# A graph layer with a mixture of experts: five stage buffers for the expert weights, and the second weights' low halves on GpSimd

### Which function is being tuned?

```
n = layernorm(x)                                   # x: 1250 nodes x 512
m = (n @ W_gcn)[src] * edge_weight[:, None]        # 41250 edges, sorted by dst; 512 -> 128
h = segment_sum(m, dst) + b_gcn
x = x + h @ W_fc.T + b_fc                          # 128 -> 512
n = layernorm(x)
probs = softmax(n @ Wr)                            # 8 experts
w, idx = top_k(probs, 2)                           # gates g: zero for the six others
x = x + sum over experts e of g[:, e] * (gelu(n @ W1[e]) @ W2[e])   # 512 -> 256 -> 512
```

### What does the change do?

Stage buffers go from two to five. The slots' rows, their transposes and the expert outputs now lie in the stage's memory. For W2, ScalarE first scales the staged weights by 256 in place, then copies them to the float16 high half; GpSimd subtracts that from the scaled weights for the low half, between its one-hot targets. W1 keeps its VectorE subtraction. The last projections and routing steps move: some earlier among the units, the rest in among the first expert tiles. Standard deviations and scales are taken for two node tiles at a time. GpSimd waits for all low halves before the first gather.

```diff
-FC_AFTER = [18, 20, 28, 30, 36, 38, 44, 46]
-LOGITS_AFTER = [3 * e + 5 for e in SUM_ENDS[:3]]
+FC_AFTER = [18, 20, 28, 30, 33, 35, 44, 46]
+LOGITS_AFTER = [3 * e + 3 for e in SUM_ENDS[:3]]
 STATS_AFTER = [v // 2 + 3 for v in FC_AFTER[:6]]
-SCALE_AFTER = [b + 1 for b in STATS_AFTER]
+STATS_AFTER[4:] = [19, 20]
+SCALE_AFTER = [STATS_AFTER[1] + 3, STATS_AFTER[3] + 3, STATS_AFTER[5] + 2]
+STD_AT = [2 * STATS_AFTER[1] + 1, 2 * STATS_AFTER[3] + 1, 2 * STATS_AFTER[5] + 1]
+NORM_AT = [2 * b for b in SCALE_AFTER]
+STAGES = 5
-        stage = sb("stage", [P, 2, KD * FFN])
+        stage = sb("stage", [P, STAGES, KD * FFN])
+        stage_flat = stage[:, :, :].rearrange("p b d -> p (b d)")
-        xt_in = sb("xt_in", [P, SB, DIM])
-        xT_h = sb("xT_h", [P, SB, 2, KD, P], F16)
+        xt_in, xT_h, y_sb = (stage_flat[:, i * SB * DIM:(i + 1) * SB * DIM] for i in range(3))
...
# SyncE: loads of the halves
-                if n >= 2:
-                    sp.wait_ge(s_split, n - 1)
+                if n >= STAGES:
+                    sp.wait_ge(s_split[(n - STAGES) % 2], (n - STAGES) // 2 + 1)
...
# GpSimd
-            for g in range(ALL_GROUPS):
+            def target(g):
                 if g >= 2:
                     pool.wait_ge(s_comb, g - 1)
                 pool.tensor_scalar(one_dst[:, g % 2, :], iota, dval[:, g:g + 1], None, ALU.is_equal).then_inc(s_odst, 1)
+            def split_low(n):
+                pool.wait_ge(s_whi, n + 1)
+                dest = w2_h[:, n // 2, :, :, :].rearrange("p s k f -> p s (k f)")
+                pool.tensor_tensor(dest[:, 1, :], stage[:, n % STAGES, :], dest[:, 0, :], ALU.subtract).then_inc(s_split[1], 1)
+            target(0)
+            target(1)
+            for v in range(UNITS):
+                for g in range(2, ALL_GROUPS):
+                    if v == 3 * g - 2:
+                        target(g)
+                if v - 1 in HIGH_AFTER and HIGH_AFTER.index(v - 1) % 2:
+                    split_low(HIGH_AFTER.index(v - 1))
...
             pool.wait_ge(s_node, 1)
+            pool.wait_ge(s_split[0], EXPERTS)
+            pool.wait_ge(s_split[1], EXPERTS)
             for m in range(EARLY_TILES):
                 fill_slots(m)
...
# ScalarE, split_high
-                act.activation(dest[:, 0, :], stage[:, n % 2, :], ACT.Copy, scale=WS).then_inc(s_whi, 1)
+                if n % 2 == 0:
+                    act.activation(dest[:, 0, :], stage[:, n % STAGES, :], ACT.Copy, scale=WS).then_inc(s_whi, 1)
+                else:
+                    act.activation(stage[:, n % STAGES, :], stage[:, n % STAGES, :], ACT.Copy, scale=WS).then_inc(s_scaled, 1)
+                    act.wait_ge(s_scaled, n // 2 + 1)
+                    act.activation(dest[:, 0, :], stage[:, n % STAGES, :], ACT.Copy).then_inc(s_whi, 1)
...
# VectorE, in the loop over batches
-                if b in LOW_AFTER:
+                if b in LOW_AFTER and LOW_AFTER.index(b) % 2 == 0:
                     split_low(LOW_AFTER.index(b))
-                if b == BATCHES - 3:
+                if b == 20:
                     numbers(0)
+                if b == 21:
                     slots(0)
-                if b == BATCHES - 2:
                     operands(0)
-            node_stats(6)
-            nodes(0)
+                if b == BATCHES - 1:
+                    nodes(0)
+                    experts_of(0)
             add_sum(4)
...
# TensorE, in the loop over units
-                if v == 40:
+                if v == 37:
                     positions(0)
-                if v == UNITS - 1:
+                if v == 43:
                     list_nodes(0)
-            aggregate(ALL_GROUPS - 1)
-            logits(3)
-            project(8)
-            combine(ALL_GROUPS - 1)
-            logits(4)
-            project(9)
# TensorE, in slot_tiles, behind turn(i) and up(i - 1)
+                    if i == 0:
+                        aggregate(ALL_GROUPS - 1)
+                        logits(3)
+                        project(8)
                     if i == 1:
+                        combine(ALL_GROUPS - 1)
+                        logits(4)
+                        project(9)
+                    if i == 3:
                         positions(1)
-                    if i == 4:
-                        list_nodes(1)
                     if i >= a + 2:
                         down(i - 2, experts.pop(i - 2))
+                    if i == 5:
+                        list_nodes(1)
```

More of the change, by code:

```diff
@@ L96 @@
 LG_AFTER = [copied_after(v) - 1 for v in LOGITS_AFTER]
+assert LG_AFTER[2] == 18
 assert max(SUM_AFTER + LG_AFTER) < BATCHES
@@ L285, in gnn_moe_kernel @@
         SB = 3
-        xt_in = sb("xt_in", [P, SB, DIM])
-        xT_h = sb("xT_h", [P, SB, 2, KD, P], F16)
+        assert STAGES * KD * FFN >= 3 * SB * DIM
+        xt_in, xT_h, y_sb = (stage_flat[:, i * SB * DIM:(i + 1) * SB * DIM] for i in range(3))
+        xt_in, y_sb = (a.rearrange("p (s d) -> p s d", s=SB) for a in (xt_in, y_sb))
+        xT_h = xT_h.bitcast(F16).rearrange("p (s h k n) -> p s h k n", s=SB, h=2, k=KD)
         adj_flat = adj[:, :, :, :].rearrange("p a b s -> p (a b s)")
@@ L310, in gnn_moe_kernel @@
         assert len(y_second) == TILES
-        y_sb = stage[:, :, :].rearrange("p b (a d) -> p (b a) d", d=DIM)
         ident = cst[:, C_ID:C_ID + P]
@@ L336, in gnn_moe_kernel @@
         s_clear = sem("aggregate_cleared")
-        s_stage = [sem("stage_in0"), sem("stage_in1")]
-        s_split = sem("expert_weights_split")
+        s_stage = [sem(f"stage_in{i}") for i in range(STAGES)]
+        s_split = [sem("up_weights_split"), sem("down_weights_split")]
         s_whi = sem("expert_weights_high")
+        s_scaled = sem("down_weights_scaled")
         dv = sem("vector_step")
@@ L453, in _ @@
                 e = n // 2
-                if n >= 2:
-                    sp.wait_ge(s_split, n - 1)
+                if n >= STAGES:
+                    sp.wait_ge(s_split[(n - STAGES) % 2], (n - STAGES) // 2 + 1)
                 w = w1[e].rearrange("(k p) f -> p k f", p=P) if n % 2 == 0 else w2[e].rearrange("(k p) d -> p k d", p=P)
-                sp.dma_start(stage[:, n % 2, :].rearrange("p (k f) -> p k f", k=KD if n % 2 == 0 else KF), w)\
-                  .then_inc(s_stage[n % 2], 16)
+                sp.dma_start(stage[:, n % STAGES, :].rearrange("p (k f) -> p k f", k=KD if n % 2 == 0 else KF), w)\
+                  .then_inc(s_stage[n % STAGES], 16)
             for t in range(TILES):
@@ L513, in _ @@
                                accum_op=ALU.add).then_inc(s_xb, 16)
-            pool.wait_ge(s_dval, 1)
-            for g in range(ALL_GROUPS):
+            def target(g):
                 if g >= 2:
@@ L519, in _ @@
                 pool.tensor_scalar(one_dst[:, g % 2, :], iota, dval[:, g:g + 1], None, ALU.is_equal).then_inc(s_odst, 1)
+            def split_low(n):
+                pool.wait_ge(s_whi, n + 1)
+                dest = w2_h[:, n // 2, :, :, :].rearrange("p s k f -> p s (k f)")
+                pool.tensor_tensor(dest[:, 1, :], stage[:, n % STAGES, :], dest[:, 0, :], ALU.subtract).then_inc(s_split[1], 1)
+            pool.wait_ge(s_dval, 1)
+            target(0)
[6 more added lines that the diff above has]
+                    split_low(HIGH_AFTER.index(v - 1))
             def fill_slots(m):
@@ L603, in split_high @@
             def split_high(n):
-                act.wait_ge(s_stage[n % 2], 16 * (n // 2 + 1))
+                act.wait_ge(s_stage[n % STAGES], 16 * (n // STAGES + 1))
                 dest = (w1_h if n % 2 == 0 else w2_h)[:, n // 2, :, :, :].rearrange("p s k f -> p s (k f)")
-                act.activation(dest[:, 0, :], stage[:, n % 2, :], ACT.Copy, scale=WS).then_inc(s_whi, 1)
+                if n % 2 == 0:
[4 more added lines that the diff above has]
+                    act.activation(dest[:, 0, :], stage[:, n % STAGES, :], ACT.Copy).then_inc(s_whi, 1)
             def copy_xg(t):
@@ L676, in copy_agg, with node_std @@
                 act.activation(part_h[0:m, :], AGG[0:m, 0:HID], ACT.Copy).then_inc(s_agg, 1)
-            def node_std(t):
-                act.wait_ge(s_mv, 3 + t + 1)
-                act.activation(std[:, t:t + 1], mv[:, t, 1:2], ACT.Sqrt, bias=eps).then_inc(s_std, 1)
+            def node_std(i):
+                act.wait_ge(s_mv, 3 + 2 * i + 2)
+                act.activation(std[:, 2 * i:2 * i + 2], mv[:, 2 * i:2 * i + 2, 1], ACT.Sqrt, bias=eps).then_inc(s_std, 1)
             def node_norm(t):
-                act.wait_ge(s_rstd, 3 + t + 1)
+                act.wait_ge(s_rstd, 3 + t // 2 + 1)
                 act.activation(xn[:, t, :], xs[:, t, :], ACT.Identity, bias=nmr[:, t:t + 1],
@@ L697, in _ @@
                     act.activation(wfcT[:, :], FC_OF[0][:, :], ACT.Copy).then_inc(s_wfcT, 1)
[L698 to L702, removed]
+                for i in range(3):
+                    if v == STD_AT[i]:
+                        node_std(i)
+                    if v == NORM_AT[i]:
```

(62 more changed lines are left out.)

### Where does the old version spend its time?

One profiled execution on the slowest core, in us unless ns is written; L12 is line 12 of the kernel. 1 busy time (PEld: TensorE's weight loads), 2 busy tenths in 40 slices (PEclk: granted clock), 3 DMA queues, 4 the chain that ended last, 5 costly groups with the idle time before them and its releaser, 6 DMA issues.

```text
span 266.5 us, 5241 instructions
## 1 busy us (share of the span) xinstructions
PE 210.7 (79%) x1831; PEld 174.8 (66%) x1831; DVE 174.6 (66%) x388; ACT 116.2 (44%) x242; POOL 73.5 (28%) x79
## 2 busy tenths in 40 slices
PE   0588889999999769691959948999799999998200
PEld 0588779999899569671947625767575777775000
DVE  1497894798993896349997768962346375356224
ACT  3166554446464164322321626343566555554000
POOL 3123370331230300000100232221323752553260
PEclk9999967899999959777797985899999999999955
DMA  6997592232450231202600372325444798786664
GB/s 201 311 268 140 89 142 81 79 107 73 141 158 0 79 115 51 77 0 79 231 8 2 125 229 80 121 87 194 118 160 157 218 292 259 243 263 196 241 184 137
DMA packets 22458, 38.21 MB, mean 143 GB/s; under 512 B 3238, under 2 KB 9324, under 8 KB 22432
## 3 DMA queue, kind: packets, MB, share of 16 engines
q1 hardware_dynamic: 15328, 21.61, 23.9%
q0 software_dynamic: 4960, 14.04, 20.9%
q10 hardware_dynamic: 2144, 2.20, 2.9%
HBM read 26.37 MB, written 11.47 MB: 142 GB/s over the span
## 4 chain that ended last, share of the span: by engine, by line
PE 52%; DVE 21%; ACT 9%; DMA 8%; issue 6%; POOL 1%; ACTq 1%; POOLq 0%; DVEq 0%
PE bank L1376 13%; PE bank L1496 9%; PE bank L1519 9%; PE bank L1349 8%; PE bank L1477 3%; DMA stage<-in_L_ffn_W 3%; DMA wgr<-in_L_ffn_Wr 3%; DVE stats L775 2%; PE bank L1402 2%; DVE w_h L945 2%; PE bank L1282 2%; PE bank L1506 2%; DVE one_src L876 2%; ACT adj L670 2%; ACT w_h L606 1%
## 5 line engine op out<-in xcount | busy, mean ns | idle before, releaser
L1376 PE MATMUL bank<-xg,adj 128*126 128x128 f32 (+1 forms) x320 | 48.5, 318 | 10.4 <-ACT adj L670 10.2
L1376 PEld LDWEIGHTS bank<-xg,adj 128*126 128x126 f32 (+1 forms) x320 | 45.5, 225 | 11.6 <-ACT adj L670 11.5
L1349 PEld LDWEIGHTS bank<-key_w,one_src 128*128 128x128 f16 x648 | 40.0, 116 | 10.3 <-issue 4.5
L1349 PE MATMUL bank<-key_w,one_src 128*128 128x60 f16 x648 | 43.2, 235 | 4.2 <-DVE key_w L883 1.9
L519 POOL TENSOR_SCALAR one_dst<-cst,dval 128x128 f32<-128x128 f32 x16 | 20.7, 1436 | 87.3 <-PE bank L1393 87.3
L525 POOL DMA_INDIRECT xt_in<-x_rows,node_i x24 | 22.9, 953 | 56.6 <-PE bank L1477 39.6
L1496 PE MATMUL bank<-w_h,xT_h 128*128 x288 | 38.0, 285 | 0.4 <-issue 0.3
L1519 PE MATMUL bank<-w_h,adj 128*128 x144 | 35.0, 379 | 1.5 <-DVE adj L1191 1.3
L1496 PEld LDWEIGHTS bank<-w_h,xT_h 128*128 128x128 f16 x288 | 28.9, 101 | 5.6 <-issue 1.4
L670 ACT ACTIVATE adj<-bank 128x420 f32<-128x420 f32 (+1 forms) x47 | 23.9, 522 | 18.1 <-PE bank L1349 18.0
L1191 DVE TENSOR_TENSOR adj<-bank,adj 128x256 f16<-128x256 f32 x24 | 10.2, 424 | 31.4 <-ACT adj L729 29.2
(11 more groups left out here) (180 smaller groups left out, 282.2 us busy)
## 6 DMA issues: line engine op xcount, KB each, us to landing
stage<-in_L_ffn_W SPq DMA_DIRECT2D x16, 512.0 KB, 3.7
y_slots<-stage SPq DMA_DIRECT2D x24, 256.0 KB, 2.8
xs<-in_L_gnn_b_fc POOLq DMA_DIRECT2D x10, 256.0 KB, 6.6
x_rows<-xn SPq DMA_DIRECT2D x10, 256.0 KB, 2.8
out<-xn SPq DMA_DIRECT2D x9, 256.0 KB
xs<-in_x ACTq DMA_DIRECT2D x2, 768.0 KB, 8.3
xs<-in_x SPq DMA_DIRECT2D x1, 768.0 KB
xt_in<-x_rows,node_i POOLq DMA_INDIRECT x24, 4.0
```

The costliest lines, as they stand in the source:

```text
L1349: ins = pe.matmul(o, one_src[:, r, q, :, u], key_w[:, r, q, :, :, k, u].rearrange("p h s -> p (h s)"), start=(k == 0), stop=(k == 1))
L1376: ins = pe.matmul(AGG[0:m, 0:HID], adj[:, g % 2, b, 0:m], xg[:, b, 0:HID], start=(b == 0), stop=(b == TILES - 1))
```

### How fast was the old version?

| | us |
|---|---|
| time, median of 3 runs | 266.42 (266.07 to 267.12) |
| the profiled execution's own time | 268.77 |
| its span, from the first to the last instruction | 266.5 |
| TensorE busy (PE) | 210.7, 79% |
| VectorE busy (DVE) | 174.6, 66% |
| ScalarE busy (ACT) | 116.2, 44% |
| GpSimd busy (POOL) | 73.5, 28% |

### What happened to the run time?

Slower: a run takes 0.87% more time than it did.

The changed kernel takes 269.09 us (266.62 to 271.92, 20 runs) against 266.8 us (264.03 to 268.51) in the same rounds: a ratio of 1.0087, 95% interval 1.0055 to 1.0119. It is 0.9% slower, where 251.4 us was forecast.

The account below looks back on a forecast made before the run. While edges are aggregated, TensorE was taken as the limit where fed, held up by the stage buffers; VectorE limits only the later part. Sum: 266.4 - 8 - 2 - 3 + 2 + 2 - 6 = 251.4 us, range 244 to 262.

Parts of the forecast that it names:

- Five buffers let the loads run ahead: Edge aggregation: loads no longer wait for stage buffers; 8 us of 10.2 us matmul waits and 2 us of slow matmuls return.
- I allow 2 us for its disturbing VectorE: Edge stage: GpSimd, which has room, takes the subtractions; disturbing VectorE adds 2 us.
- 3 us of it count: Later edge stage: eight low halves moved off VectorE free 9.8 us there, of which 3 us shorten the time.
- 2 us for ScalarE's passes: Edge stage: eight more ScalarE passes, 8.4 us in all, may delay adjacency copies by 2 us.
- Earlier projections and a spread-out routing start the steady expert tiles sooner: Behind the edges: steady expert tiles start sooner, gaining 6 us beyond the gain upstream.
- The way to slower that was named: GpSimd's eight subtractions take about 14 us each, gathers start 6 us late, about 272 us; chance of slower 0.07.

### Why was the prediction wrong?

Forecast were 251.4 us, 244 to 262; the kernel takes 269.09 us against 266.8. Two parts of the change lose more than the rest gains, and each was shown by undoing it. One is GpSimd's subtraction, during which VectorE's steps stand still; the other is the order of the last routing steps, which now stand behind work that waits for gathered rows. With the eight low halves of W2 back on VectorE (and ScalarE's second pass gone) it takes 263.0 us, 6.1 less. With the steps behind the edges back in their old order it takes 261.42 us, 7.7 less. With both undone it takes 253.88 us, 5.1% under the kernel before (interval 4.6 to 5.6%). So what was left of the change was worth 13 us, and the two losses 15 us.

- **"Five buffers let the loads run ahead" (8 us of waits and 2 us of slow matmuls given back).** The mechanism held: the aggregation matmuls waited 1.1 instead of 10.4 us, and between 87 and 100 us TensorE was busy for 12.68 instead of 8.42 us at a granted clock of 1.00 instead of 0.74. The 13 us by which the kernel with both losses undone gains hold this and the earlier steps among the edges, which end 9.9 us sooner in it (136.5 against 146.4 us); the two were not run apart, so the 10 us are not confirmed as a size. Even with both losses undone TensorE waits 6.7 us for VectorE's one-hot steps, 1.9 us before: with the loads ahead, VectorE is the next limit.
- **"I allow 2 us for its disturbing VectorE" (GpSimd's subtractions).** This is the first step that failed. Seven of the eight subtractions held up one VectorE instruction each until they were over: 12.2 us in all, more than the 9.8 us that VectorE was relieved of. Four of the seven, 6.8 us, lay on the chain of waits, which runs largely through VectorE from about 65 us on. The price of a GpSimd instruction was looked for in GpSimd's idle time; it is paid on VectorE, by the whole instruction. When the subtraction was cut to 8 of its 1024 columns, the kernel took 262.62 us, 6.5 less, and the edge matmuls ended 5.7 to 8.9 us sooner. The 1.436 us at which GpSimd's comparison averaged before was read as its length; it takes 0.60 us at its shortest, and one of 2.08 us stood under VectorE's steps, so the wait for one another was already there to be seen. The Trainium skill, "SBUF — State Buffer", section "SBUF: two separate sides", calls the port pair that VectorE and GpSimd share "an exclusive lock, not a bandwidth split", held for the whole instruction by whoever starts first; a VectorE instruction with two SBUF inputs takes part in it against a GpSimd instruction that reads SBUF. The trace agrees: a 24-column step with both inputs in SBUF took 2.11 instead of 0.18 us, while a step that reads PSUM ran in 0.17 us under a subtraction.
- **"3 us of it count" (VectorE's relief), with 2 us for ScalarE's passes.** The net of 1 us came close, but by luck: between the kernel with the subtraction cut to 8 columns and the one with all low halves on VectorE and one ScalarE pass less lie 0.4 us (262.62 and 263.0), which is not clear of the spread. By the chains of waits among the edges both terms were sized too small. The first kernel's chain holds six of ScalarE's passes for W2 (6.0 us where 2 were allowed), the second kernel's ten VectorE subtractions against two (9.2 us more where 3 were counted). What each is worth alone was not run.
- **"Earlier projections and a spread-out routing start the steady expert tiles sooner" (6 us gained).** This failed in its sign. The first gather did start 5.0 us sooner (146.2 against 151.2). But TensorE's transposes of the first tile were put ahead of the last aggregation, and its up product ahead of the last combination, so that all routing of the remaining nodes waited for gathered rows. TensorE stood for 4.95 us, and the last aggregation then took 4.51 instead of 2.39 us, at a granted clock of 0.50 instead of 1.00. Two more table loads stood in the way of the second tile. The list of the remaining slots, which the tiles behind the first few need, came at 183.2 instead of 175.5 us. I had looked at when the tiles can start, and not at what they then stand in front of. With the old order and the same edges, the list came at 169.7 us and the kernel took 261.42 us.
- **The way to slower that was named**, subtractions of 14 us each that delay the gathers, did not occur: they took 2.43 us on average and the last ended at 123.6 us, 22.7 us before the first gather. That the kernel did get slower was not for this reason.

Two finer points. Moving the last aggregation alone ahead of the first transposes brought nothing (269.27 us); the last combination stayed behind the first tile's up product, which waits for the same gathered rows. And leaving out the late square roots, which takes away both added table loads, gave about 3 us (265.95): part of the loss by order, not its whole. The rest was not split further.

### What carries over to other kernels?

Cost an instruction that is moved to GpSimd by what VectorE does meanwhile: add up to one whole GpSimd duration of VectorE time for each, however short the VectorE instruction that meets it, and move it only where VectorE waits or reads PSUM (one step of 0.17 us shows the latter here). Before work is put ahead of other work on an in-order engine, ask what it waits for: a consumer of a gather that is placed in front of independent work turns the gather's latency into a delay of all that follows. When several parts of a change act in stages behind one another, time each undone alone and then all together; here a gain of 5% lay under a loss of 1%.

### What did the runs show of the hardware?

- While GpSimd subtracts two SBUF operands, a VectorE instruction with both inputs in SBUF does not run slower, it does not run: 24 columns took 2.11 us, 1680 columns 2.95 us. A step with one input in PSUM took 0.17 us under a subtraction. It goes the other way as well: a subtraction that started under a VectorE instruction took 2.98 us where the shortest took 2.12.
- The 1024-column subtraction took 2.12 us at the shortest on GpSimd and 1.19 us on VectorE, where the multiplication by 256 was part of it.
- Each change of ScalarE's function between square root and Gelu showed a table load of 1.28 us, with 1.31 us between the steps around it (162.22 to 163.53 us), and two of them in the way of the second tile cost about 3 us. The Trainium skill, "ScalarE: Activation LUTs", section "What ACT_TABLE_LOAD costs", gives 1283 ns for the load and about 1380 ns for a drain with it, about 2.66 us together. The trace agrees with the load and not with the sum: 1.31 us from step to step leave no room for the drain.
- The last aggregation's 20 matmuls took 2.39 us at a granted clock of 1.00 (2.4 GHz) when TensorE came to them from work, and 4.51 us at 0.50 (1.2 GHz) when it had stood for 4.95 us and done four transposes since. Just ahead of that stand the granted clock was 1.00 (142.70 to 144.60 us).
